# Four rounds of the last block summed by GpSimd, and a new order for transposed sums, early copies and layer waits

**Profiler page.** How to read it: one execution, slowest core, us unless ns; L and a number is a source line. 1 busy time by engine, 2 the same in 40 slices (tenths; PEclk the granted TensorE clock), 3 DMA queues, 4 the chain that set the end, 5 groups by cost and what they waited for, 6 DMA issues and landing times.

```text
span 449.8 us, 9993 instructions
## 1 busy us (share of the span) xinstructions
PE 412.0 (92%) x3080; PEld 230.6 (51%) x3080; DVE 328.1 (73%) x321; ACT 328.8 (73%) x2596; POOL 242.8 (54%) x261
## 2 busy tenths in 40 slices
PE   0277979999999999999999999999999999998996
PEld 0144545556655655556645555566555656643432
DVE  1056885998897989979988979998979899811011
ACT  2219796995599999985899999876999985730101
POOL 6777777777777777777777777777500000000000
PEclk9999999999999999999999999999999999999999
DMA  4444554111111111111111111115200000000000
GB/s 138 150 121 121 135 152 130 33 27 28 28 28 27 28 28 28 29 28 26 28 29 28 26 28 28 27 28 147 71 2 1 2 1 1 2 1 0 0 0 0
DMA packets 11783, 19.53 MB, mean 43 GB/s; under 512 B 5041, under 2 KB 5169, under 8 KB 11602
## 3 DMA queue, kind: packets, MB, share of 16 engines
q0 software_dynamic: 8192, 8.40, 10.4%
q1 hardware_dynamic: 3250, 10.36, 6.9%
q10 hardware_dynamic: 288, 0.13, 0.2%
HBM read 18.88 MB, written 0.00 MB: 42 GB/s over the span
## 4 chain that ended last, share of the span: by engine, by line
PE 89%; issue 3%; POOL 3%; DVE 3%; DMA 1%; DVEq 0%
PE t_ps L598 38%; PE t_ps L586 13%; PE z_ps L617 13%; PE z_ps L626 7%; PE xt_ps L565 4%; PE t_ps L685 4%; POOL x_nat L407 3%; PE t_ps L697 3%; PE xt_ps L685 2%; PE t_ps L600 2%; DVE prod L537 1%; PE z_ps L685 1%; DVE x L499 1%; DMA x_nat<-in_tbl,ids_all 1%; DVE prod_nat L521 1%
## 5 line engine op out<-in xcount | busy, mean ns | idle before, releaser
L407 POOL DMA_INDIRECT x_nat<-in_tbl,ids_all x256 | 242.3, 947 | 79.1 <-issue 75.0
L474 ACT ACTIVATE prod_nat<-prod_nat 128x64 f32<-128x64 f32 x1024 | 244.7, 241 | 17.9 <-DVE prod_nat L521 17.7
L537 DVE TENSOR_TENSOR prod<-t_ps,x 128x1024 f32<-128x1024 f32 x176 | 205.3, 1215 | 27.1 <-PE t_ps L600 27.1
L598 PE MATMUL t_ps<-x,k_sb 64*128 64x256 f32 x768 | 191.7, 392 | 7.1 <-DVE x L499 7.0
L474 ACT ACTIVATION_READ_ACCUMULATOR prod_nat<-prod_nat 128x1 f32 x1024 | 191.7, 187 | 0.0
L600 PE MATMUL t_ps<-x,k_sb 64*128 64x256 f32 x704 | 176.8, 391 | 0.0
L598 PEld LDWEIGHTS t_ps<-x,k_sb 64*128 64x128 f32 x768 | 139.1, 189 | 58.1 <-DVE prod L537 25.8
L600 PEld LDWEIGHTS t_ps<-x,k_sb 64*128 64x128 f32 x704 | 127.2, 189 | 0.0
L521 DVE TENSOR_TENSOR prod_nat<-t_ps,x_nat 128x1024 f32<-128x1024 f32 x64 | 76.4, 1216 | 13.4 <-PE t_ps L586 13.1
L438 ACT ACTIVATE x_junk<-x_nat 128x64 f32<-128x64 f32 x256 | 61.4, 241 | 27.3 <-DMA x_nat<-in_tbl,ids_all 27.0
L586 PE MATMUL t_ps<-k_sb,x 64*128 64x512 f32 x256 | 66.1, 613 | 0.6 <-DVE x L499 0.6
(11 more groups left out here) (47 smaller groups left out, 129.3 us busy)
## 6 DMA issues: line engine op xcount, KB each, us to landing
k_sb<-in_kmat SPq DMA_DIRECT2D x16, 512.0 KB, 3.4
x_nat<-in_tbl,ids_all POOLq DMA_INDIRECT x256, 2.5
x_nat<-in_w SPq DMA_DIRECT2D x1, 1024.0 KB, 5.6
x_nat<-in_w SPq DMA_DIRECT2D x1, 512.0 KB, 6.9
x_nat<-in_w SPq DMA_DIRECT2D x2, 128.0 KB, 6.1
z_sb<-in_dense_t SPq DMA_DIRECT2D x2, 64.0 KB
ids_all<-in_ids ACTq DMA_DIRECT2D x1, 96.0 KB, 3.7
ids_all<-in_ids ACTq DMA_DIRECT2D x1, 32.0 KB, 1.9
```

What stands on the lines that cost most here:

```text
L407: nc.gpsimd.indirect_dma_start(x_nat[:, b % X_BLOCKS, c, D * f:D * f + D], None, tables[f], bass.IndirectOffsetOnAxis(ap=ids_all[:, at:at ...
L474: last = nc.scalar.activation(part, part, COPY, accum_out=z_nat[:, b % 2, c, row:row + 1])
L537: last = nc.vector.tensor_tensor(dst[:, :, at:at + n, :], src[:, :, at:at + n, :], xj, ALU.mult)
L598: nc.tensor.matmul(t_ps[:, s % T_SLOTS, j * W:j * W + W], k_sb[0:D, at], x2_of(b)[0:D, a, :], start=True, stop=True)
```

**Timings so far.**

| | before |
|---|---|
| time, median of 3 runs | 450.98 us (450.94 to 451.19) |
| profiled execution | 451.6 us, span 449.8 us |
| TensorE busy (matmul) | 412.0 us (92%) |
| VectorE busy | 328.1 us (73%) |
| ScalarE busy | 328.8 us (73%) |
| GpSimd busy | 242.8 us (54%) |
| granted TensorE clock | 0.996 |
| TensorE waits before L648 (transposed embedding sums) | 1.6 us and 0.6 us |
| TensorE wait before L708 (layer 3) | 0.9 us, once |

**Reference program.**

```python
e = stack([tbl_f[ids[:, f]] for f in range(32)], axis=1)      # (1024, 32, 64)
II, JJ = np.triu_indices(32, k=1)                             # 496 pairs
z = sum(x, axis=-1)                                           # x = e: (1024, 32)
outer = einsum('bpd,pde,bpe->bp', x[:, II], kernels, x[:, JJ])  # (1024, 496)
h = concatenate([z, outer, dense_ctx], axis=1)                # (1024, 544)
h = maximum(h @ W_top1 + b_top1, 0)                           # 512
h = maximum(h @ W_top2 + b_top2, 0)                           # 256
y = h @ W_top3                                                # 1
```

**Patch.** Rounds 3, 8, 11 and 15 of the last block are computed with samples as partitions. VectorE writes their products to `prod_pool`, which lies in the half of `x2` that the third block has left free, and GpSimd, after its last gather, adds up the 64 values of each sum in six halving steps of `tensor_tensor` (the sixth, into `z_pool`, in two instructions), seven instructions a super. TensorE adds `z_pool`, transposed by a matmul with the identity, to `z_ps` behind the last wide round. In the plan, the transposes of pairs are no longer in the batch that has the sums of the embeddings or the ScalarE sums; single pairs are transposed up to the 12th, and VectorE copies these before the product of the unit ahead of them. Layer 2 and 3 wait for each output they read instead of for all, VectorE's first layer outputs are written before the last sums are copied, and layer 3 of the first half comes before layer 2 of the second.

```diff
 NAT_ROUNDS = [2, 6, 9, 13, 16, 20, 25, 29]
 SUM_ROUNDS = [rnd for rnd in range(ROUNDS) if rnd not in NAT_ROUNDS]
+POOL_ROUNDS = [3, 8, 11, 15]
 WIDE, NARROW = ROUNDS_A_Z, ROUNDS_A_Z // 2
 assert len(SUM_ROUNDS) == WIDE + NARROW and len(NAT_ROUNDS) == NARROW
 NARROW_Z, NAT_Z, LAST_Z = SUB, SUB + 1, SUB + 2
...
     return SUPERS[A_ROUND * rnd] + SUPERS[A_ROUND * rnd + 1]
-for _rnd in NAT_ROUNDS:
+for _rnd in NAT_ROUNDS + POOL_ROUNDS:
     _units = round_units(_rnd)
     assert all(unit == (_units[0][0], _units[0][1] + k) for k, unit in enumerate(_units))
...
     NAT_DONE, XSUM_LAG = 12, 2
     EARLY_LAG, EARLY_ROUNDS = 1, 6
     A_BATCH = 2
-    SINGLE_PAIRS = 8
+    SINGLE_PAIRS = 12
     with ExitStack() as ctx:
         def sb(name, shape, dt=fp32):
...
         x_nat = sb("x_nat", [PART, X_BLOCKS, CHUNKS, F * D])
         prod_nat = sb("prod_nat", [PART, NAT_SLOTS, 2 * HB])
         z_nat = sb("z_nat", [PART, 2, CHUNKS, PART])
+        z_pool = sb("z_pool", [PART, SUB, CHUNKS, PART])
         ids_all = sb("ids_all", [PART, HALVES * BT * F], i32)
         ident = sb("ident", [PART, PART])
         SEL0 = ROWS - 2
...
         w_all = x_nat[:, W_BLOCK % X_BLOCKS, :, :].rearrange("p c n -> p (c n)")
         w1_sb = w_all[:, 0:Z_TILES * H1].rearrange("p (t n) -> p t n", n=H1)
         w2_sb = w_all[:, Z_TILES * H1:Z_TILES * H1 + N1 * H2].rearrange("p (k n) -> p k n", n=H2)
+        POOL_SLOTS = 4
+        prod_pool = x2[:, W_BLOCK % X_BLOCKS, :, :].rearrange("p n b -> p (n b)")\
+            .rearrange("p (s n) -> p s n", s=POOL_SLOTS)
         h1_sb = k_sb[:, 0:N1 * B].rearrange("p (n b) -> p n b", b=B)
         h2_sb = k_sb[:, N1 * B:(N1 + N2) * B].rearrange("p (n b) -> p n b", b=B)
         y_sb = k_sb[0:1, (N1 + N2) * B:(N1 + N2) * B + B]
...
         s_prod = sem("prod_ready")
         s_sum = sem("sum_rounds_done")
         s_nat = sem("nat_sums_done")
+        s_tree = sem("pool_additions_done")
+        s_zpool = sem("z_pool_cleared")
         s_natt = sem("nat_sums_transposed")
         s_xsum = sem("embedding_sums_done")
         s_xsumt = sem("embedding_sums_transposed")
...
         s_out = sem("out_stored")
         GATHERED = 16 * 2 * CHUNKS
+        TREE = 5 + 2
         PAIRS = BLOCKS * NF
         ALL_S = BLOCKS * S
-        T_ROUNDS = [g for g in range(BLOCKS * ROUNDS) if g % ROUNDS in SUM_ROUNDS]
+        BY_POOL = [(BLOCKS - 1) * ROUNDS + rnd for rnd in POOL_ROUNDS]
+        T_ROUNDS = [g for g in range(BLOCKS * ROUNDS) if g % ROUNDS in SUM_ROUNDS and g not in BY_POOL]
         BATCHES = [[g] for g in T_ROUNDS[:EARLY_ROUNDS]]
         BATCHES += [T_ROUNDS[k:k + A_BATCH] for k in range(EARLY_ROUNDS, len(T_ROUNDS), A_BATCH)]
         OPENS = (0, WIDE)
         CLOSES = (WIDE - 1, WIDE + NARROW - 1)
-        T_SUPERS = [s for s in range(BLOCKS * S) if s // A_ROUND % ROUNDS not in NAT_ROUNDS]
+        T_SUPERS = [s for s in range(BLOCKS * S) if s // A_ROUND in T_ROUNDS]
+        POOL_SUPERS = [s for s in range(BLOCKS * S) if s // A_ROUND in BY_POOL]
         NAT_SUPERS = [s for s in range(BLOCKS * S) if s // A_ROUND % ROUNDS in NAT_ROUNDS]
         ALL_INNER = [s for s in range(ALL_S) if SUPERS[s % S][0][1] is None]
...
                 if batches < len(BATCHES) and units - SUM_LAG >= A_ROUND * (BATCHES[batches][-1] + 1):
                     sum_batch()
-                    if pairs >= SINGLE_PAIRS:
-                        transpose(2)
                     if summed < len(due) and batches >= due[summed]:
                         plan.append(("embedding sums", summed))
                         summed += 1
...
                         plan.append(("nat sums", nats))
                         nats += 1
                         now += PAIR
+                    elif pairs >= SINGLE_PAIRS:
+                        transpose(2)
             elif batches < EARLY_ROUNDS and units - EARLY_LAG >= A_ROUND * (BATCHES[batches][-1] + 1):
                 sum_batch()
...
         assert nats == BLOCKS - 1 and summed == BLOCKS
+        x_early = list(plan)
+        for i in range(1, len(plan)):
+            if plan[i][0] == "pairs" and plan[i][1][0] < SINGLE_PAIRS and plan[i - 1][0] == "unit":
+                x_early[i - 1:i + 1] = [plan[i], plan[i - 1]]
         z_dve, z_act = [], []
         for what, n in plan:
...
         LAYERS = []
         for h in range(HALVES):
             LAYERS += [(1, h, n) for n in range(N1)]
+            if h > 0:
+                LAYERS.append((3, h - 1, 0))
             LAYERS += [(2, h, n) for n in range(N2)]
-        LAYERS += [(3, h, 0) for h in range(HALVES)]
+        LAYERS.append((3, HALVES - 1, 0))
         BANKS = 2 * T_SLOTS + 2
         def t_slot(q):
...
                             x_nat[:, b % X_BLOCKS, c, D * f:D * f + D], None, tables[f],
                             bass.IndirectOffsetOnAxis(ap=ids_all[:, at:at + 1], axis=0),
                         ).then_inc(s_gather[slot], 16)
+            nc.gpsimd.memset(z_pool[:, :, :, :], 0.0).then_inc(s_zpool, 1)
+            for q, s in enumerate(POOL_SUPERS):
+                k, c = 2 * SUM_ROUNDS.index(s // A_ROUND % ROUNDS), s % A_ROUND
+                part = prod_pool[:, q % POOL_SLOTS, :].rearrange("p (n d) -> p n d", d=D)
+                pool.wait_ge(s_prod, s + 1)
+                half, done = D // 2, q * TREE
+                while half > 1:
+                    nc.gpsimd.tensor_tensor(part[:, :, 0:half], part[:, :, 0:half], part[:, :, half:2 * half],
+                                            ALU.add).then_inc(s_tree, 1)
+                    done += 1
+                    pool.wait_ge(s_tree, done)
+                    half //= 2
+                pool.wait_ge(s_zpool, 1)
+                sums = prod_pool[:, q % POOL_SLOTS, :].rearrange("p (r i j e d) -> p r j i e d", r=2, i=A_ROUND, j=SUB, e=2)
+                rows = z_pool[:, :, c, :].rearrange("p j (i r w) -> p r j i w", r=2, w=ROWS)
+                for r in range(2):
+                    nc.gpsimd.tensor_tensor(rows[:, r, :, :, k:k + 2], sums[:, r, :, :, :, 0], sums[:, r, :, :, :, 1],
+                                            ALU.add).then_inc(s_tree, 1)
         @block.scalar
         def _(act):
...
         @block.vector
         def _(dve):
+            def evict(q):
+                layer, h, n = LAYERS[q]
+                dve.wait_ge(s_layer, q + 1)
+                if layer == 3:
+                    nc.vector.tensor_copy(y_sb[0:1, cols(h)], bank(q)[ROWS * h:ROWS * h + 1, :]).then_inc(s_hdve, 1)
+                else:
+                    bias, dst = (b1_sb, h1_sb) if layer == 1 else (b2_sb, h2_sb)
+                    nc.vector.tensor_scalar(dst[:, n, cols(h)], bank(q), bias[:, n:n + 1], 0.0, ALU.add, ALU.max)\
+                        .then_inc(s_hdve, 1)
             nc.vector.memset(ident[:, :], 0.0).then_inc(s_const, 1)
             nc.vector.memset(select[:, :], 0.0).then_inc(s_const, 1)
             dve.wait_ge(s_const, 2)
             nc.vector.memset(select[0:D, SEL0:SEL0 + 1], 1.0).then_inc(s_const, 1)
             nc.vector.memset(select[D:PART, SEL0 + 1:SEL0 + 2], 1.0).then_inc(s_const, 1)
             nc.vector.memset(z_sb[:, LAST_Z, :], 0.0).then_inc(s_const, 1)
-            for what, s in plan:
+            for what, s in x_early:
                 if what == "pairs":
                     b, m = pair_m(s[0] + s[1] - 1)
                     dve.wait_ge(s_xt, s[0] + s[1])
...
                                               z_ps[:, :].rearrange("p (j b) -> p j b", b=W)).then_inc(s_zdve, 1)
                     else:
                         nc.vector.tensor_copy(z_sb[:, NARROW_Z, block_cols(b)], z_ps[:, 0:W]).then_inc(s_zdve, 1)
+                if what == "layer 1":
+                    dve.wait_ge(s_small, 48)
+                    for q in range(1, N1, 2):
+                        evict(q)
                 if what != "unit":
                     continue
                 b, units = s // S, SUPERS[s % S]
                 dve.wait_ge(s_t, s + 1)
-                if s in NAT_SUPERS:
-                    q = NAT_SUPERS.index(s)
-                    if q >= NAT_SLOTS:
-                        dve.wait_ge(s_nat, q - NAT_SLOTS + 1)
+                if s in NAT_SUPERS + POOL_SUPERS:
+                    if s in NAT_SUPERS:
+                        q = NAT_SUPERS.index(s)
+                        slot = prod_nat[:, q % NAT_SLOTS, :]
+                        if q >= NAT_SLOTS:
+                            dve.wait_ge(s_nat, q - NAT_SLOTS + 1)
+                    else:
+                        q = POOL_SUPERS.index(s)
+                        slot = prod_pool[:, q % POOL_SLOTS, :]
+                        if q == 0:
+                            dve.wait_ge(s_prod, (W_BLOCK + 1) * S)
+                        if q >= POOL_SLOTS:
+                            dve.wait_ge(s_tree, (q - POOL_SLOTS + 1) * TREE)
                     at = PART * round_units(s // A_ROUND % ROUNDS)[0][1]
                     view = lambda t: t.rearrange("p (r e) -> p r e", r=2)
```

(55 more changed lines are left out.)

**Estimate beforehand.** TensorE and VectorE were taken to share the limit in the last block. Gains of 1.2 (GpSimd rounds), 2.9 (layers), 3 (early copies) and 1.5 us (transposed sums) summed to 8.6 us: 442.4 us, between 439 and 447 us.

**After the run.** New time over old: 0.9902, so faster.

The changed kernel takes 446.57 us (median of 6 runs, 445.93 to 447.4) against 450.96 us of the kernel before in the same runs (450.67 to 451.46): a ratio of 0.9902, 95% interval 0.9889 to 0.9915. It is faster by 4.4 us. The profiled execution took 446.6 us, its span is 444.8 us.

What follows compares the result with a forecast made beforehand.

Steps and rivals of the forecast that it cites:

- Transposed sums in batches of their own: Waits of 2.4 us before L639 and 2.2 us before L648: part stays, transposes move to other batches; gain 1.5 us.
- Early copies: L598's 7.0 us of waits for copies of x: up to 1.2 us saved each, partly where gathers set pace; 3 us.
- GpSimd rounds: Last block: four rounds of sums leave TensorE; gain is idle time after two batches, about 2 us, less additions: 1.2 us.
- Layers: Two waits before L697, 2.4 us together, end, and about half a microsecond before the last layer: 2.9 us.
- The feared end: GpSimd trees at 13 us a super end near 427 us, TensorE waits: about 460 us; chance of slower 0.05.

Runs made afterwards that it cites:

- the whole old plan: Changed kernel with shared batches for transposed sums, single pairs up to the 8th, no early copies; GpSimd rounds and layers kept: 448.61 us, ratio 0.994.

**Why the prediction was right in direction and gave twice the gain.**

The forecast was 442.4 us, 8.6 us faster, between 439 and 447 us; measured were 446.57 us, 4.4 us faster. The range holds it, close to its upper end. The gains it added up were there, and one, the transposed sums, was three times as large; but a cost of about 7 us was not in it. That the range held is partly luck, as the two misses are of opposite sign: without that cost the kernel took 439.81 us.

- **The main cause of the measured time.** The changed kernel was 8.7 us ahead of the one before at the first product of the last block: 0.9 us from the start, which varies that much between executions, 3.1 us by product 40 of the first block, from the early copies and single pairs, and 4.8 us because TensorE and VectorE no longer wait for one another around the transposed sums. There it overtook GpSimd's gathers, which are issued one every 1.25 us in this kernel, in the one before and in all the others. TensorE stood 4.54 us before a transpose whose gather had not landed and then ran at half clock until about 313 us, and eight products later the lead was 1.4 us. Some 3.6 us more came by the end: 1.9 us from the layers, 0.75 us from the GpSimd rounds, and 0.9 us that a kernel without those rounds gained in the same stretch too. With the last eight pairs transposed 4 to 26 units later, and no other edit, the kernel took 439.81 us: 6.8 us of the changed kernel's time are this wait and its clock.
- **The step that failed.** The forecast held the gathers for a limit only at the start ("some of this lies in the stretch where the gathers set the pace") and added the gains of all stages. But the order of TensorE's work is fixed when the kernel is built, from an estimate of when each gather has landed. In the kernel before, TensorE came to these transposes 8.7 us later and did not wait. The last gather is issued at 322 us before and after, so a kernel that is faster by enough meets the gathers somewhere. With the early copies undone the kernel took 444.91 us, no more than with them.
- **What made that wait.** With the load of the dense layers' weights moved out of the way, the awaited pair was there at 303.86 us instead of 308.08 us, but TensorE then waited 3.62 us for a later one, and the time was 445.37 us. Both the load and the pace take part, and the pace alone is enough to catch TensorE.
- **Transposed sums in batches of their own: forecast 1.5 us, measured 4.9 us.** This was the mis-sized term on the other side. In the kernel that waits for no late gather, putting them back into shared batches raised the time from 439.81 to 444.73 us. The forecast counted part of TensorE's waits, 4.6 us in all (2.4 us before the transposed ScalarE sums, 2.2 us before those of the embeddings, which stand in the table of before). The loss is better counted where the limit is: VectorE idled 1.59 us at one such batch and now idles 0.49 us. Five of the six shared batches lie between product 40 of the first block and the last block, and the lead grew there by 4.8 us, in steps of 0.7 to 1.7 us.
- **Early copies: forecast 3 us, 1.45 to 3.1 us by the traces.** From VectorE's product 20 to its product 40 of the first block (it makes 64 a block) the changed kernel gained 3.1 us on the one before, and as much on itself with the early copies undone (which was 2.9 us behind at the same products of blocks 0 and 1). Only part of it is the wait itself, which the forecast named: TensorE's wait for VectorE's copy near 64 us fell from 2.31 to 1.18 us. Most of the rest is the clock, which it did not name: behind that 2.31 us wait the kernel before ran at half clock from 65.7 to 69.1 us, and with early copies it did not. In one other execution without early copies (of the kernel with the whole old plan, 448.61 us) the clock stayed up behind the same wait, and against it they are worth 1.45 us. So the size came out near the forecast for a reason that is half another. In the changed kernel none of it was left at the end.
- **GpSimd rounds: forecast 1.2 us, measured 0.2 us in the medians (446.79 us without them) and 0.75 us in the traces.** The reasoning was right that the 4 us of sums that leave TensorE are not the gain, as VectorE keeps its products: by the traces the idle time that goes is about 2.1 us (2 us forecast), and the closing with the additions takes 1.4 us back. The additions on TensorE took 1.16 us instead of 0.9 us, and VectorE idled 0.78 us for them. GpSimd took 3.75 us a super (under 6 forecast) and no one waited for it. By the Trainium skill, "GPSIMD Engine Reference", section "4.1 Engine selection", two-input elementwise work is about 2 times slower on GpSimd than on VectorE. Here 512 sums a partition took 1.28 us and 1024 products on VectorE, which reads one input from PSUM, 1.22 us: 2.1 times a value, which agrees. The feared end, in which GpSimd takes 13 us a super and TensorE waits for it until 427 us instead of 366 us, was far off. It was also priced too low, at 460 us: that wait stands in TensorE's fixed order ahead of the rest of the kernel, so that 61 us of waiting on 442.4 us make about 503 us (an estimate from the forecast's own numbers).
- **Layers: forecast 2.9 us, read as 1.9 us.** From the end of the last narrow sums to the end of the span the kernel before took 449.8 - 411.27 = 38.5 us and the changed one 444.8 - 408.19 = 36.6 us. The first wait, 1.5 us, went as forecast. But layer 3 of both halves had run side by side in 1.88 us; split in two it takes 1.8 us before layer 2 of the second half, where a wait of 0.9 us had been, and 1.9 us at the end, where 2.8 us had been. The split gains nothing by these two traces. No run had the layers alone, so this term rests on traces; in those of the other kernels with the new layers the same stretch is as short.

**What to carry to other kernels.**

Where one queue runs at a fixed pace of its own, here one gather every 1.25 us from the start to 322 us, compare every fixed place at which another engine waits for it with the time at which it will be reached after the change; gains ahead of that place don't add to those behind it. Widen the slack of those places in the same change: moving the last eight pairs 12 us back in the plan's own time was worth 6.8 us. And where two engines take turns, price a wait by the idle time of the one that is the limit behind it, not by that of the one at which the profile books it.

**What the runs showed of the hardware that was not expected.**

A short wait can cost twice. After waits of 4.54, 3.62 and 2.90 us TensorE's clock was granted at 0.50 (1.2 GHz); after one of 1.41 us it stayed at 1.00. Two runs price it: the kernel with late weights and the one without early copies got the same pair at 313.77 and 313.82 us, and eight products into the block the first was 1.2 us behind the second (317.7 and 316.5 us), with its clock in between granted at 0.50, the seventh column of its window:

```profile
314.00:316.00 2.00, 2.00 (x6) 0.91 (x7) 0.69 (x1) 2.00 (x19) 1.70 (x2) 0.50 0.16 33
```

After 2.31 us it went both ways. TensorE waits 2.31 us for a copy near 64 us in the kernel before, in the changed kernel without early copies, and in the changed kernel with the whole old plan, which also puts the transposed sums back into shared batches. Windows just behind the wait, in this order, and last of the changed kernel, where it is 1.18 us:

```profile
66.00:69.00 3.00, 3.00 (x18) 0.59 (x16) 1.22 (x1) 2.95 (x21) 2.39 (x3) 0.50 0.50 154
64.00:67.00 3.00, 3.00 (x16) 1.45 (x20) 1.07 (x1) 3.00 (x27) 2.26 (x3) 0.50 0.57 196
64.00:67.00 3.00, 3.00 (x28) 1.21 (x27) 1.22 (x1) 3.00 (x27) 2.25 (x3) 1.00 0.54 197
66.00:69.00 3.00, 3.00 (x18) 1.43 (x18) 1.70 (x3) 2.98 (x26) 2.31 (x3) 1.00 0.46 148
```

The second and the third have the same plan up to here and VectorE reaches product 20 in both at 58.7 us, but product 32 at 79.5 and 77.8 us. So the fall of the clock cost 1.7 us.

The Trainium skill, "TensorE: Matmul & The Clock Gate", section "Part 1: The HAM clock gate (the "warmup" mystery)", says that half clock is the default and that activity releases it. The traces agree: the clock falls after TensorE has stood and comes back while it works.

The mean granted clock of a whole execution shows this too. It is 0.992 in five of six executions of the changed kernel, 1.000 in all eight with early copies and late pairs, and 0.996 or 0.992 in all fourteen of the kernel before that ran beside the experiments.

The load of the weights (1.75 MB) does hold up a gather. Counting 32 packets a gather in order, the awaited pair's last gather was issued at 301.6 us in the changed kernel and moved its packets from 305.3 to 307.2 us, while those of the load ran from 301.1 to 308.4 us. With the weights late it was issued at 301.5 us and moved them from 303.1 to 303.5 us. Without the GpSimd rounds it was as late as in the changed kernel (305.0 to 306.9 us), though the profile's time to landing is at most 2.5 us there and 6.4 us in the changed kernel; that figure can't be relied on here. By what rule the packets of the two queues take turns stays open.
